# Graph layer with H transposed by VectorE from quartered rows instead of by DMA

**Trace summary.** The page is one execution under the profiler, slowest core; times in us unless marked ns, Lnnn a source line. Parts: engine busy times, 40 slices in busy tenths (PEclk is TensorE's granted clock), DMA queues, the critical chain, the costliest instruction groups (busy, mean ns, idle before and its releaser), DMA issues.

```text
span 722.3 us, 10358 instructions
## 1 busy us (share of the span) xinstructions
PE 711.2 (98%) x3073; PEld 548.8 (76%) x3073; DVE 512.1 (71%) x1253; ACT 338.9 (47%) x671; POOL 262.0 (36%) x325
## 2 busy tenths in 40 slices
PE   8999999999999999999999999999999999999996
PEld 7766888678885788858888588876888668886785
DVE  4849677796677876777867767678677796674625
ACT  6515365244734357252661627515366244743434
POOL 0312653036430463305442055411553035430444
PEclk9999999999999999999999999999999999999999
DMA  8519502764019520296005860076502751011001
GB/s 307 196 63 233 171 0 60 183 139 146 1 58 232 123 109 0 83 236 165 39 0 138 192 193 0 1 180 167 174 0 54 191 133 29 1 29 59 1 1 58
DMA packets 88708, 74.88 MB, mean 104 GB/s; under 512 B 69224, under 2 KB 70128, under 8 KB 88688
## 3 DMA queue, kind: packets, MB, share of 16 engines
q1 hardware_dynamic: 88688, 74.64, 38.2%
HBM read 51.52 MB, written 8.42 MB: 83 GB/s over the span
## 4 chain that ended last, share of the span: by engine, by line
PE 94%; DMA 2%; DVE 1%; issue 1%; POOL 1%; ACT 0%; POOLq 0%; SPq 0%; DVEq 0%
PE bank L881 16%; PE bank L798 16%; PE bank L872 15%; PE bank L852 15%; PE bank L898 14%; PE bank L791 14%; PE bank L772 2%; PE bank L860 1%; DMA adj_sb<-in_adj 1%; DMA dinv_row<-degrees 1%; PE bank L781 1%; PE bank L752 0%; POOL add_lo L437 0%; DVE resid L709 0%; DVE stats L495 0%
## 5 line engine op out<-in xcount | busy, mean ns | idle before, releaser
L881 PE MATMUL bank<-feat,H 128*128 128x512 f32 x512 | 119.0, 392 | 0.0
L798 PE MATMUL bank<-HT,mid 128*128 128x512 f32 x512 | 118.1, 390 | 0.5 <-issue 0.5
L872 PE MATMUL bank<-w,hidT 128*128 128x257 f32 x512 | 113.9, 379 | 0.0
L898 PE MATMUL bank<-mid,HT 128*128 128x512 f32 x496 | 113.7, 389 | 0.0
L798 PEld LDWEIGHTS bank<-HT,mid 128*128 128x128 f32 x512 | 95.9, 188 | 21.3 <-issue 1.3
L852 PE MATMUL bank<-vT,w 128*128 128x512 f32 x256 | 111.3, 592 | 0.4 <-DVE vT L568 0.4
L881 PEld LDWEIGHTS bank<-feat,H 128*128 128x128 f32 x512 | 96.1, 188 | 19.9
L872 PEld LDWEIGHTS bank<-w,hidT 128*128 128x128 f32 x512 | 96.8, 189 | 14.9
L898 PEld LDWEIGHTS bank<-mid,HT 128*128 128x128 f32 x496 | 93.1, 188 | 19.3
L324 ACT ACTIVATE hidT<-bank,b1col 128x512 f32<-128x512 f32 x64 | 43.8, 684 | 126.8 <-PE bank L852 126.8
L791 PE MATMUL bank<-feat,H 128*128 128x512 f32 x448 | 102.7, 389 | 0.0
(11 more groups left out here) (84 smaller groups left out, 810.9 us busy)
## 6 DMA issues: line engine op xcount, KB each, us to landing
adj_sb<-in_adj SPq DMA_DIRECT2D x64, 512.0 KB, 5.3
x_sb<-in_x SPq DMA_DIRECT2D x32, 256.0 KB, 3.4
out<-resid SPq DMA_DIRECT2D x31, 256.0 KB, 2.8
w_row<-in_adj SPq DMA_DIRECT2D x8, 512.0 KB, 6.5
dinv_row<-degrees SPq DMA_DIRECT2D x8, 512.0 KB, 5.4
HT<-H SPq DMA_TRANSPOSE x56, 4.8
w<-in_w2t SPq DMA_DIRECT2D x1, 512.0 KB, 6.3
w<-in_w1t SPq DMA_DIRECT2D x1, 512.0 KB, 6.5
```

The costliest lines, as they stand in the source:

```text
L798: mm = nc.tensor.matmul(banks[g][:, :], mid[:, k, part * D + b * P:part * D + (b + 1) * P], HT[:, k, h * BANK:(h + 1) * BANK], start=(k == ...
L872: mm = nc.tensor.matmul(banks[Q_BANK[j]][:, 0:D + 1], hidT[:, b, j * P:(j + 1) * P], w2[:, b, :], start=(b == 0), stop=(b == HB - 1))
L881: mm = nc.tensor.matmul(banks[P_BANK[j]][:, :], H[:, k, j * P:(j + 1) * P], feat[:, k, :], start=(k == 0), stop=(k == K - 1))
L898: mm = nc.tensor.matmul(banks[S_BANK[j]][:, :], HT[:, k, j * P:(j + 1) * P], mid[:, k, :], start=(k == 0), stop=(k == K - 1))
```

**Timings so far.**

| what | value |
|---|---|
| device time, median of 3 (range) | 723.72 us (723.36 to 723.76) |
| profiled execution: its own time, its span | 724.11 us, 722.3 us |
| TensorE busy (share of the span) | 711.2 us (98%) |
| VectorE busy | 512.1 us (71%) |
| ScalarE, GpSimd busy | 338.9 us (47%), 262.0 us (36%) |
| TensorE's load at L860 (sum of squares) waiting for GpSimd's parts | 6.4 us in 8 waits, longest 1.0 us |
| landing of DMAs: adjacency 512 KB, x 256 KB, result 256 KB, transpose | 5.3, 3.4, 2.8, 4.8 us (medians) |

**Computes.**

```python
def hypergraph_conv(x, adj, W, b):
    H = (adj != 0).astype(x.dtype)
    w = adj.reshape(N, -1)[:, :C]                    # the first row of adj
    xw = jnp.einsum('ncd,hd->nch', x, W)
    Dn = jnp.einsum('nce,ne->nc', H, w);  Dn = where(Dn > 0, 1 / Dn, 0)
    Be = H.sum(axis=1);                   Be = where(Be > 0, 1 / Be, 0)
    m = Be[:, :, None] * jnp.einsum('nce,nch->neh', H, xw)
    return Dn[:, :, None] * jnp.einsum('nce,neh->nch', H, m) + b
h = layer_norm(relu(hypergraph_conv(x, adj, W1, b1)), gamma, beta)    # 256 -> 512
y = hypergraph_conv(h, adj, W2, b2) + x                               # 512 -> 256
out = layernorm(x + y)
```

**Patch.** A DMA no longer transposes a slice of H16. SyncE stores the slice to device memory as rows (`save_h`), and four DMAs read it back so that the 32 partitions of quarter q hold columns 256 q to 256 q + 255 of all 128 rows (`load_quarters`). VectorE turns blocks of 32 x 32 from there into HT16 (`turn_h`), eight times for a graph. Since a partition then receives every eighth column of H, hyperedge e = 8 p + t is put on partition p of tile t, and TensorE takes each tile of H at a step of 8 (`edges`) in u, in p and in the first graph's own transposes. Two arrays used only in the first graph now share the memory of `parts`.

```diff
+    Q, SQ = P // 32, 32
+    h_rows = nc.dram_tensor("h_rows", [K, Q, SQ, C], BF16, kind="Internal").ap()
+        quarters = sb("quarters", [P, RING, Q, C // Q], BF16)        # RING = 4
+        def edges(rows, k, j):
+            return rows[:, k, :].rearrange("p (e t) -> p t e", t=K)[:, j]
...
-            def transpose_h(k):
-                sp.dma_start(HT16[:, :, k * P:(k + 1) * P], H16[:, k, :], transpose=True).then_inc(ht16_in, 16)
+            def save_h(k):
+                sp.dma_start(h_rows[k].rearrange("c b e -> (c b) e"), H16[:, k, :]).then_inc(rows_out[k % 2], 16)
+            def load_quarters(n, k):
+                sp.wait_ge(rows_out[k % 2], 16 * (n * PAIRS - PAIRS + k // 2 + 1))
+                for q in range(Q):
+                    sp.dma_start(quarters[q * SQ:(q + 1) * SQ, k % RING, :, :],
+                                 h_rows[k, :, :, q * (C // Q):(q + 1) * (C // Q)].rearrange("c b r -> b c r")
+                                 ).then_inc(quarters_in[k % RING], 16)
...
                     for k in range(SLOTS, K):
                         sp.wait_ge(h16_set, (n + 1) * K + k - SLOTS + 1)
                         load_adj(n + 1, k)
-                        transpose_h(k - SLOTS)
+                        save_h(k - SLOTS)
+                        if k > SLOTS:
+                            load_quarters(n + 1, k - SLOTS - 1)
+                    load_quarters(n + 1, SLOTS - 1)
                     for i in range(PAIRS):
                         sp.wait_ge(h16_set, (n + 1) * K + SLOTS + i + 1)
                         load_x(n + 1, i)
-                        transpose_h(SLOTS + i)
+                        save_h(SLOTS + i)
+                        load_quarters(n + 1, SLOTS + i)
...
+            def turn_h(n, k):
+                dve.wait_ge(quarters_in[k % RING], 16 * Q * (2 * n - 2 + k // RING + 1))
+                nc.vector.transpose(
+                    HT16[:, :, k * P:(k + 1) * P].rearrange("p t (c b) -> p c t b", b=SQ),
+                    quarters[:, k % RING, :, :].rearrange("p c (a t) -> p c t a", t=K)).then_inc(ht16_set, 1)
...
                 if not last:
                     row_sum(n + 1, 0)
+                    turn_h(n + 1, 0)
+                    turn_h(n + 1, 1)
+                    turn_h(n + 1, 2)
                 add_square(0, 1)
...
                     set_h16(n + 1, 4)
+                    turn_h(n + 1, 3)
                 add_square(1, 1)
...
+                    if not last and i >= 2:
+                        turn_h(n + 1, 2 + i)
                     store_q(2 * i)
...
+                    if not last and j in (5, 6):
+                        turn_h(n + 1, j + 1)
...
-                            mm = nc.tensor.matmul(banks[U_BANK[j]][:, :], H[:, k, j * P:(j + 1) * P],
+                            mm = nc.tensor.matmul(banks[U_BANK[j]][:, :], edges(H, k, j),
```

More of the change, by code:

```diff
@@ L13 @@
 SLOTS = 4
+RING = 4
 BANK = 512
@@ L88, in graph_kernel @@
         diagonal = sb("diagonal", [P, KH, P])
-        beta_cols = sb("beta_cols", [P, HB, P])
-        gamma_cols = sb("gamma_cols", [P, HB, P])
         b2_row = sb("b2_row", [P, D])
@@ L101, in graph_kernel @@
         whole = sb("whole", [P, 2, D])
+        parts_bytes = nc.sbuf_base
         parts = sb("parts", [P, 2, BANK], F32R)
+        beta_cols = nc.alloc_sbuf_tensor_at("beta_cols", [P, HB, P], F32, offset=parts_bytes)
+        gamma_cols = nc.alloc_sbuf_tensor_at("gamma_cols", [P, HB, P], F32, offset=parts_bytes + 2048)
         gcol = sb("gcol", [P, HB])
@@ L142, in graph_kernel @@
         h16_set, h_even, h_odd = sem("h16_set"), sem("h_even"), sem("h_odd")
-        ht16_in, ht_scalar, ht_vector = sem("ht16_in"), sem("ht_scalar"), sem("ht_vector")
+        rows_out = [sem(f"rows_out{i}") for i in range(2)]
+        quarters_in = [sem(f"quarters_in{i}") for i in range(RING)]
+        ht16_set = sem("ht16_set")
+        ht_scalar, ht_vector = sem("ht_scalar"), sem("ht_vector")
         x_hi, x_lo, resid_set = sem("x_hi"), sem("x_lo"), sem("resid_set")
@@ L284, in graph @@
                     act.wait_ge(binv_set, n * K)
-                    act.wait_ge(ht16_in, 16 * K * n)
+                    act.wait_ge(ht16_set, K * n)
                     for j in HT_SCALAR[:3]:
@@ L533, in graph @@
                     dve.wait_ge(s_done, n * K)
-                    dve.wait_ge(ht16_in, 16 * K * n)
+                    dve.wait_ge(ht16_set, K * n)
                     store_ht(HT_VECTOR[0])
@@ L751, in turn @@
                     for j in range(K):
-                        mm = nc.tensor.transpose(turned[k % 2][:, j, :], H16[:, k, j * P:(j + 1) * P], ident16[:])
+                        mm = nc.tensor.transpose(turned[k % 2][:, j, :], edges(H16, k, j), ident16[:])
                     mm.then_inc(turn_done, 1)
@@ L765, in graph @@
                                     mm = nc.tensor.matmul(banks[TURN_BANK[0]][:, j:j + 1],
-                                                          H16[:, i, j * P:(j + 1) * P], ones16[:],
+                                                          edges(H16, i, j), ones16[:],
                                                           start=(i == 0), stop=(i == K - 1))
@@ L771, in graph @@
                         for j in range(LATE):
-                            mm = nc.tensor.matmul(banks[j][:, :], H[:, k, j * P:(j + 1) * P],
+                            mm = nc.tensor.matmul(banks[j][:, :], edges(H, k, j),
                                                   feat[:, k, :], start=(k == 0), stop=(k == K - 1))
@@ L880, in graph @@
                             pe.wait_ge(q_lo, n * K + k + 1)
-                        mm = nc.tensor.matmul(banks[P_BANK[j]][:, :], H[:, k, j * P:(j + 1) * P],
+                        mm = nc.tensor.matmul(banks[P_BANK[j]][:, :], edges(H, k, j),
                                               feat[:, k, :], start=(k == 0), stop=(k == K - 1))
```

**Effect.** Slower: a run takes 15.0% more time than it did.

The changed kernel takes 831.77 us (median of four runs, 830.69 to 834.76) against 723.74 us for the kernel before in the same comparison: slower, ratio 1.150 with a 95% interval of 1.1471 to 1.153. The profiled execution has a span of 829.1 us.

What follows compares the result with a forecast made beforehand. The prediction took TensorE, busy for 98% of the span, as the bound. Removing the DMA transposes wins nothing; seven graphs at about 7 us add 49 us to about 724 us, giving 772 us, range 738 to 805.

Steps and rivals of the forecast that it cites:

- VectorE's wait in stage z: Slice 2's quarters come at about 323 us, the sum of squares starts some 9.4 us later, about 8 us reaches the end.
- TensorE's step of 8 costs nothing as long as the load stays under 229 ns: In TensorE's reads of H: no cost while the 188 ns weight load stays hidden behind a product every 229 ns.
- doubled to 376 ns: Weight load doubled by the step: 1024 products would add up to 147 ns each, 150 us, beyond the range.
- seven graphs at about 7 us, 49 us: Steady sum of the loss reaching the end: seven graphs x about 7 us = 49 us.
- the turn at 1.2 us: VectorE, before the first sum of squares: three turns at 1.2 us, 3.6 us, nearly fit 2.98 us of idle time.
- TensorE already waits for that sum: End of the stage: TensorE already waits 6.4 us in eight waits, so about 8 of 9.4 us reaches the end.
- lie in idle time: Turns in later stages fall in idle time of VectorE.
- landing waits and issue times: SyncE waits for each slice's write to land, then issues four reads at about 0.35 us; each further slice adds 3.5 us.

**Why the prediction missed its range.**

It forecast a slowdown through VectorE's wait in stage z (the products with the first weights, whose squares VectorE sums), 772 us with a range up to 805; the kernel takes 831.77. Direction and main mechanism were right. Of the 60 us that were missing, about 35 belong to the seven prefetches (in each the H of the next graph is prepared), which were priced too low, and 23 to the step of 8, which the sum put at nothing.

- **Main cause, forecast and shown.** VectorE waits for the quarters of H that are not yet back from device memory, with the sum of squares that TensorE needs behind that wait in its list. With the turns kept but nothing to wait for in six of the seven prefetches, the kernel took 779.53 us: the wait is worth 52.2 of the 108 us. That kernel also left out the saves and reads of the six prefetches; with every save and read kept and no turns, it took 747.93 us, against 746.59 to 747.73 us for the kernel before with the step of 8 alone, so the traffic by itself costs next to nothing. In the steady graph looked at, the third slice's quarters came 13.9 us into stage z (forecast: about 13), and TensorE lost 9.04 us (from 13.85 to 22.89 us; forecast: about 8).

- **A step that failed: "TensorE's step of 8 costs nothing as long as the load stays under 229 ns".** The condition was not met, and the sum had no term for that case. A load of 128 columns of H went from 188 to about 330 ns, the loads came back to back, and one product took 247 ns instead of 229. The kernel before with the step alone took 746.79 us, 23.4 us more: 1.1 to 1.2 us in each of stages u and p, and 5.5 us in the first graph, whose stage z began at 54.71 instead of 49.22 us. The forecast knew only the two sides, free or doubled to 376 ns and a pitch to match; between them, loads that overlap each other (448 loads of 329 ns kept the weight load busy for 110.1 us in all) made 142 ns more of length into 18 ns more of pace. The Trainium skill says in "SBUF — State Buffer", section "Door 1: The DMA port swizzle", that each access that crosses to a new line of 16 bytes pays a penalty. The trace agrees in direction, with 330 ns instead of 188: eight fp32 values are 32 bytes, so every column lies in another line.

- **The term most mis-sized: seven graphs at about 7 us, 49 us.** Against the step alone the seven cost 83.6 us. From its stage z to that of the next graph the first graph took 160.53 - 54.18 = 106.35 us instead of 144.31 - 54.71 = 89.60, which is 16.8 us more; the six after it took 762.85 - 160.53 = 602.3 us instead of 679.83 - 144.31 = 535.5, some 11.1 us more each. In the first, the compares begin only inside stage z, so the first save was issued at 58.22 us, 4.0 us into the stage, where a steady graph has it 2.3 us ahead of the stage; stage z up to its sum took 83.28 - 54.18 = 29.1 us instead of 63.43 - 49.22 = 14.2. In the other six this stretch took 22.75 to 24.06 us instead of 13.85, so 8.9 to 10.2 us were lost there, and the rest in stages q and p.

- **A term mis-sized: the turn at 1.2 us.** It was taken from the row sum over as many columns; a turn takes 2.0 us. Three of them are then 6 us against 2.98 us of idle time. By itself this cost 1.0 us in stage z, as the kernel whose turns wait for nothing shows (14.84 against 13.85 us).

- **A reading that was off: "TensorE already waits for that sum".** The 6.4 us in eight waits were those of its weight load; its products, which set the pace, stood still there for 0.2 us in all. Some slack there was all the same: a sum that VectorE began 10.8 us later reached TensorE as 9.04 us.

- **Turns in later stages "lie in idle time".** Not all of them. Two of 2.0 us stand among the stores of q, and stage p then waits some 0.8 us for the last pieces of q and takes 17.55 us instead of 15.90; all turns together cost 2.65 us a graph by their length in the kernel where they wait for nothing.

- **Why the quarters are late: in part open, and the near hit in part luck.** The forecast counted landing waits and issue times one after another. When later graphs read rows that had long landed, so that SyncE never stood still for them, the kernel still took 821.45 us, and the third turn came only 1.4 us earlier. DMA engines at a share of 0.93 to 1.03 through that stretch point to the amount to be moved; a run with fewer bytes in it wasn't tried with the turns waiting.

The traces add up: 23.4 us for the step, 16.8 us for the first prefetch, 15.9 us for the length of the turns in the other six (2.65 us each) and 602.3 - 551.4 = 50.9 us for their waits (551.4 us is what the same six graphs took with turns that wait for nothing; the medians of the two kernels gave 52.2) make 107.0 us, where the spans of the two kernels differ by 829.1 - 722.3 = 106.8.

**What to carry to other kernels.**

Before a transfer is replaced by a trip through memory, ask which engine's list will wait for it and what stands behind that wait: here the DMAs alone added about 1 us at most, and the same DMAs with a wait placed ahead of a sum that TensorE needs added more than 50. A weight load hidden behind its product has only so much room (17.4 us of idle over 448 loads is 39 ns each): here a load longer by 142 ns cost 18 ns a product, so a change of its access pattern has to be priced even where the loads were never waited for. The first pass of a software pipeline deserves its own line in the sum.

**What the runs showed of the hardware.**

- Loads at a step of 8 were slower in both types: 188 to 330 ns for fp32, and in the first graph 95 to 101 ns before against 142 to 171 ns after for bf16 at a granted clock of 1.00 in both, where the step is 16 bytes. The 64 bf16 products of one column each, every one with a load of its own, took 4.01 us instead of 1.75.

- VectorE's turn of 128 x 1024 bf16 values takes 2.0 us, against 1.22 us for the row sum over as many. Whether the operation or its reading at a step of 8 makes it so wasn't tried.

- TensorE's granted clock fell after it had stood still. Two stretches of the changed kernel with or after a stall, the end of stage z in a steady graph and in the first (length; PE, PEld, DVE, ACT, POOL busy; granted clock, DMA share, GB/s):

```profile
374.10:384.83 10.73, 3.80 (x6) 1.18 (x5) 9.89 (x12) 5.35 (x9) 1.28 (x1) 0.68 0.18 47
```

```profile
78.20:83.30 5.10, 3.80 (x5) 1.20 (x5) 5.10 (x7) 4.11 (x7) 1.35 (x1) 0.50 0.02 5
```

  A granted clock of 0.50 is 1.2 of 2.4 GHz. TensorE had stood still for 5.5 us ahead of its last four instructions of z in the steady graph and for 11.7 us in the first. Those four then took 3.8 us, where 32 take 13.9. In four of the six steady graphs this is covered, as TensorE waits 1.4 us for its next input anyway. In the first graph and in two steady ones the lower clock lasts into the first half of stage q, which took 92.47 - 84.30 = 8.2 us in the first instead of 70.76 - 63.99 = 6.8, and 8.2 and 7.7 us in the other two instead of 6.8; here is one of those, from its sum of squares on:

```profile
284.70:293.87 9.17, 9.17 (x34) 7.72 (x35) 8.65 (x21) 2.46 (x4) 2.20 (x2) 0.79 0.47 142
```

- The clock also fell where TensorE had not stood still. In the kernel before with the step of 8 alone, the 64 products of one column kept it busy for 4.0 us in the first graph; the six products of 512 columns behind them ran at a granted clock of 0.50 and took 2.91 us, where they took 1.61 before. A part of the 5.5 us that the step cost in the first graph is this.
